# Layer 2's first 512 rows normalized in two halves, small steps with a PSUM operand, and pair transposes one chunk later

**Profile.** One profiled execution on the slowest core, in us unless ns is written; L12 is line 12 of the kernel. 1 busy time (PEld: TensorE's weight loads), 2 busy tenths in 40 slices (PEclk: granted clock), 3 DMA queues, 4 the chain that ended last, 5 costly groups with the idle time before them and its releaser, 6 DMA issues.

```text
span 1005.6 us, 7910 instructions
## 1 busy us (share of the span) xinstructions
PE 951.9 (95%) x2566; PEld 448.6 (45%) x2566; DVE 755.8 (75%) x1124; ACT 218.1 (22%) x805; POOL 173.6 (17%) x95
## 2 busy tenths in 40 slices
PE   3869999999999999999999999999969999999995
PEld 1324444444445455454554444444433444444442
DVE  2568799899977766777767777777768977887771
ACT  0354455655511101110111000000024211101101
POOL 1556577657400000000000000000012000000000
PEclk9989999999999999999999999999989999999998
DMA  9999999999999898988988999999982799999800
GB/s 235 273 340 294 314 314 319 285 265 310 286 342 276 271 296 258 273 260 270 299 248 277 316 294 298 309 307 305 312 265 86 241 333 317 309 295 291 283 0 21
DMA packets 156232, 273.68 MB, mean 272 GB/s; under 512 B 5760, under 2 KB 35360, under 8 KB 156192
## 3 DMA queue, kind: packets, MB, share of 16 engines
q1 hardware_dynamic: 81088, 137.90, 46.1%
q10 hardware_dynamic: 75040, 135.28, 43.1%
q0 software_dynamic: 64, 0.02, 0.0%
HBM read 271.07 MB, written 2.10 MB: 272 GB/s over the span
## 4 chain that ended last, share of the span: by engine, by line
PE 83%; SPq 6%; DMA 4%; DVE 4%; ACT 1%; issue 1%; POOL 0%; POOLq 0%; ACTq 0%; DVEq 0%
PE agg L699 78%; DMA raw<-in_adj 4%; SPq L232 3%; PE y L766 2%; DVE turned L539 2%; SPq L243 1%; PE y_own L782 1%; PE y_own L733 1%; PE y L764 1%; ACT projected L347 1%; DVE stats L597 0%; ACT odd L389 0%; PE own_turned L722 0%; PE rows_turned L774 0%; DVE newton L611 0%
## 5 line engine op out<-in xcount | busy, mean ns | idle before, releaser
L539 DVE STREAM_TRANSPOSE turned<-raw 128x1024 f32<-128x1024 f32 x512 | 622.7, 1234 | 204.9 <-PE agg L699 167.8
L699 PE MATMUL agg<-turned,odd 128*128 128x512 f32 x1024 | 448.6, 594 | 2.2 <-ACT odd L389 2.2
L699 PEld LDWEIGHTS agg<-turned,odd 128*128 128x128 f32 x1024 | 191.2, 191 | 227.9 <-issue 219.4
L699 PE MATMUL agg<-turned,even 128*128 128x512 f32 x512 | 230.1, 609 | 17.2 <-DVE turned L539 8.5
L699 PE MATMUL agg<-turned,projected 128*128 128x512 f32 x512 | 220.6, 592 | 0.0
L312 POOL TENSOR_TENSOR projected<-raw 128x1024 f32<-128x1024 f32 x64 | 148.9, 2361 | 98.9 <-ACT projected L347 60.4
L699 PEld LDWEIGHTS agg<-turned,even 128*128 128x128 f32 x512 | 98.8, 195 | 141.6 <-issue 114.9
L699 PEld LDWEIGHTS agg<-turned,projected 128*128 128x128 f32 x512 | 97.0, 190 | 120.5 <-issue 120.3
L347 ACT ACTIVATE projected<-projected 128x256 f32<-128x256 f32 x256 | 102.4, 401 | 16.5 <-issue 14.6
L335 POOL TENSOR_TENSOR even<-even,normed_t 128x512 f32<-128x512 f32 x8 | 10.1, 1263 | 501.7 <-ACT normed_t L425 501.7
L383 ACT ACTIVATE std<-var_eps 128x4 f32<-128x4 f32 x32 | 6.6, 205 | 219.8 <-DVE var_eps L605 219.4
(11 more groups left out here) (86 smaller groups left out, 298.5 us busy)
## 6 DMA issues: line engine op xcount, KB each, us to landing
raw<-in_adj ACTq DMA_DIRECT2D x118, 1024.0 KB, 15.4
raw<-in_adj SPq DMA_DIRECT2D x118, 1024.0 KB, 13.8
raw<-in_adj SPq DMA_DIRECT2D x20, 512.0 KB, 15.5
raw<-in_adj ACTq DMA_DIRECT2D x20, 512.0 KB, 15.3
out<-even SPq DMA_DIRECT2D x32, 64.0 KB, 13.8
even<-in_x SPq DMA_DIRECT2D x8, 128.0 KB, 12.2
even<-in_x ACTq DMA_DIRECT2D x8, 128.0 KB, 13.7
normed_t<-in_L_gnn_W SPq DMA_DIRECT2D x1, 128.0 KB, 9.3
```

The costliest lines, as they stand in the source:

```text
L539: done = nc.vector.transpose(turned[:, p % TURNED_RING].rearrange("p b (g r) -> p g b r", g=GROUPS), squares)
L699: last = nc.tensor.matmul(agg[:, k % 2, :], operand, turned[:, p % TURNED_RING, b, :], start=n == 0 and b == 0, stop=n == PAIRS - 1 and b ...
```

**Old kernel.**

| what | value |
|---|---|
| time, median of 3 runs | 1004.76 us (1004.64 to 1006.2) |
| the profiled execution's own time | 1007.46 us |
| its span in the trace | 1005.6 us |
| PE busy in the span | 951.9 us (95%) |
| DVE, ACT, POOL busy | 755.8, 218.1, 173.6 us |
| chain that ended last | PE 83%, DMA-issue queue of SP 6%, DMA 4%, DVE 4%, ACT 1% |
| DMA | 273.68 MB, mean 272 GB/s |

**Computes.**

```python
def _L2_gnn_ref(x, A, W, b, gamma, beta):
    h = A @ (x @ W) + b
    mean = jnp.mean(h, axis=0)
    var = jnp.mean((h - mean) ** 2, axis=0)
    h = gamma * (h - mean) * jax.lax.rsqrt(var + EPS) + beta
    return jnp.where(h >= 0, h, NEG_SLOPE * h)
...
x = _layernorm(x + _L0_gnn_ref(x, adj, ...), axis=-1)
x = _layernorm(x + _L1_gnn_ref(x, adj, ...), axis=-1)
x = _layernorm(x + _L2_gnn_ref(x, adj, ...), axis=-1)
x = _layernorm(x + _L3_gnn_ref(x, adj, ...), axis=-1)   # (h @ W_self + (adj @ h / deg) @ W_neigh)
```

**Modification.** The first 512 rows of layer 2 go through the stage in two halves of 256, with flags of their own, and VectorE adds their residual instead of GpSimd. The first two blocks are released to TensorE as soon as they are normed. The banks of the transposes are shared out anew: the halves take banks 0 and 1, chunk 1 bank 2, and each later chunk is transposed after the first pair of the chunk two before it. In layer 2's row norm the reciprocal and the Newton result live in PSUM (`sums`), so each of the small two-operand steps reads one operand from there; a copy brings the result to SBUF. The batch norm's shift is one instruction instead of two. The turn of pair 7 comes after both halves, and the pairs turned inside the rounds come one round later, with pairs 14 and 15 after the last. Other edits only pass the new counts and the block number on.

```diff
+        def row_half(h):
+            return slice(CHUNK // 2 * h, CHUNK // 2 * (h + 1))
+
+        def two(h):
+            return slice(2 * h, 2 * h + 2)
...
-        def unnormed(layer, c):
+        def row_bank(c, b):
+
+            return row_banks[(c + 1 if c else b // 2) % len(row_banks)]
+
+        def unnormed(layer, c, b):
             if layer == BATCHNORM:
-                return row_banks[c % len(row_banks)].rearrange("p (b d) -> p b d", b=BLOCK_SET)
-            return new[:, (CHUNKS * layer + c) % 2, :, :]
+                return row_bank(c, b)[:, columns(b)]
+            return new[:, (CHUNKS * layer + c) % 2, b, :]
...
-            for m in range(CHUNKS):
-                pool.wait_ge(leaky_done, m + 1)
+            for m in range(1, CHUNKS):
+                pool.wait_ge(leaky_done, m)
                 nc.gpsimd.tensor_tensor(even_t[:, m, :], even_t[:, m, :], normed_t[:, m % 2, :],
                                         ALU.add).then_inc(residual_added, 1)
...
+            def leaky(to, of):
+                return nc.scalar.activation(to, of, ACT.Prelu, scale=bn_scale[:, 0:1], bias=bn_shift[:, 0:1], alpha=SLOPE)
+
+            def scale_first(h):
+                act.wait_ge(bn_ready, 2)
+                leaky(normed_t[:, 0, row_half(h)], products[:, 0, row_half(h)]).then_inc(first_leaky, 1)
+
+            def root_first(h):
+                act.wait_ge(first_var, h + 1)
+                nc.scalar.activation(std[:, 0, two(h)], var_eps[:, 0, two(h)], ACT.Sqrt).then_inc(first_std, 1)
+
+            def normalize_first(h):
+                act.wait_ge(first_norm, h + 1)
+                for b in (2 * h, 2 * h + 1):
+                    done = nc.scalar.activation(odd[:, b, :], unnormed(BATCHNORM, 0, b), ACT.Identity,
+                                                scale=self_rstd[:, b:b + 1], bias=minus_mean[:, 0, b:b + 1])
+                done.then_inc(x_normed if h else first_normed, 1)
+
             def scale_products(m):
-                if m == 0:
-                    act.wait_ge(bn_ready, 2)
-                else:
-                    act.wait_ge(product_copied, CHUNKS)
-                if m >= 2:
-                    act.wait_ge(residual_added, m - 1)
-                nc.scalar.activation(normed_t[:, m % 2, :], products[:, m, :], ACT.Prelu, scale=bn_scale[:, 0:1],
-                                     bias=bn_shift[:, 0:1], alpha=SLOPE).then_inc(leaky_done, 1)
+                act.wait_ge(product_copied, CHUNKS)
+                if m == 2:
+                    act.wait_ge(first_added, 2)
+                elif m > 2:
+                    act.wait_ge(residual_added, m - 2)
+                leaky(normed_t[:, m % 2, :], products[:, m, :]).then_inc(leaky_done, 1)
...
-            scale_products(0)
+            scale_first(0)
+            scale_first(1)
             scale_products(1)
+            root_first(0)
+            normalize_first(0)
+            root_first(1)
+            scale_products(2)
+            normalize_first(1)
             load(SLABS * CHUNKS * SAGE + 3)
-            for m in range(CHUNKS):
-                root(BATCHNORM, m, m % 2)
+            for m in range(1, CHUNKS):
+                root(BATCHNORM, m)
                 if m + 2 < CHUNKS:
                     scale_products(m + 2)
                 normalize(BATCHNORM, m)
...
+            def refine(r, root_of, square, scratch, first=None):
+
+                first = r if first is None else first
+                step(nc.vector.reciprocal(first, root_of))
+                step(nc.vector.scalar_tensor_tensor(out=scratch, in0=first, scalar=-0.5, in1=square,
...
-                step(nc.vector.tensor_tensor(scratch, scratch, r, ALU.mult))
...
+                step(nc.vector.tensor_tensor(scratch, scratch, first, ALU.mult))
+                step(nc.vector.scalar_tensor_tensor(out=r, in0=scratch, scalar=1.5, in1=first,
                                                     op0=ALU.add, op1=ALU.mult))
...
             def factors(layer, c):
...
-                dve.wait_ge(std_ready, e + 1)
+                dve.wait_ge(std_ready, norm_count(layer, c))
+                if layer == BATCHNORM:
+                    row_factors(e % 2, scale_of(layer, c), slice(0, BLOCK_SET), norm_ready)
+                    return
...
+            def row_factors(parity, to, blocks, done):
+
+                count = blocks.stop - blocks.start
+                inverse, result = (sums[:, BLOCK_SET * i:BLOCK_SET * i + count] for i in range(2))
+                refine(result, std[:, parity, blocks], var_eps[:, parity, blocks], newton[:, parity, blocks], inverse)
+                nc.vector.tensor_copy(to, result)
+                nc.vector.scalar_tensor_tensor(out=minus_mean[:, parity, blocks], in0=mean_var[:, parity, blocks, 0],
+                                               scalar=-1.0, in1=result, op0=ALU.mult, op1=ALU.mult).then_inc(done, 1)
+
+            def add_first(h):
+                dve.wait_ge(first_leaky, h + 1)
+                nc.vector.tensor_tensor(even_t[:, 0, row_half(h)], even_t[:, 0, row_half(h)], normed_t[:, 0, row_half(h)],
+                                        ALU.add).then_inc(first_added, 1)
+
+            def variances_first(h):
+                dve.wait_ge(first_flipped, h + 1)
+                for b in (2 * h, 2 * h + 1):
+                    last = nc.vector.bn_stats(stats[:, 0, b, :], unnormed(BATCHNORM, 0, b))
+                step(last)
+                for b in (2 * h, 2 * h + 1):
+                    last = nc.vector.bn_aggr(mean_var[:, 0, b, :], stats[:, 0, b, :])
+                step(last)
+                nc.vector.tensor_scalar(var_eps[:, 0, two(h)], mean_var[:, 0, two(h), 1], EPS, None,
+                                        ALU.add).then_inc(first_var, 1)
+
+            def factors_first(h):
+                dve.wait_ge(first_std, h + 1)
+                row_factors(0, self_rstd[:, two(h)], two(h), first_norm)
...
             dve.wait_ge(bn_ready, 1)
-            step(nc.vector.tensor_tensor(bn_shift[:, :], bn_mean[:, :], bn_scale[:, :], ALU.mult))
-            nc.vector.tensor_tensor(bn_shift[:, :], bn_shift[:, :], beta2[:, :], ALU.add).then_inc(bn_ready, 1)
+            nc.vector.scalar_tensor_tensor(out=bn_shift[:, :], in0=bn_mean[:, :], scalar=bn_scale[:, 0:1], in1=beta2[:, :],
+                                           op0=ALU.mult, op1=ALU.add).then_inc(bn_ready, 1)
+            add_first(0)
+            add_first(1)
+            variances_first(0)
+            factors_first(0)
+            variances_first(1)
+            factors_first(1)
             turn(SAGE, 0, TURNED_RING - 1)
-            for m in range(CHUNKS):
-                dve.wait_ge(rows_flipped, m + 1)
+            for m in range(1, CHUNKS):
+                dve.wait_ge(rows_flipped, m)
                 statistics(BATCHNORM, m)
                 variances(BATCHNORM, m)
-                if m:
-                    turn(SAGE, 0, TURNED_RING + m - 1)
+                if m > 1:
+                    turn(SAGE, 0, TURNED_RING + m - 2)
                 factors(BATCHNORM, m)
+            turn(SAGE, 0, PAIRS - 2)
             turn(SAGE, 0, PAIRS - 1)
...
                             pe.wait_ge(x_loaded[m // BLOCK_SET][at % BLOCK_SET // 2], LOAD)
                         elif layer == BATCHNORM:
                             pe.wait_ge(projected_copied, m + 1)
+                        elif layer == SAGE and at < 2:
+                            pe.wait_ge(first_normed, 1)
                         else:
                             pe.wait_ge(x_normed, CHUNKS * (layer - 1) + m + 1)
...
+            def flip_first(h):
+                pe.wait_ge(first_added, h + 1)
+                for b in (2 * h, 2 * h + 1):
+                    last = nc.tensor.transpose(row_bank(0, b)[:, columns(b)], even_t[:, 0, columns(b)], ident[:, :])
+                last.then_inc(first_flipped, 1)
+
             def flip_products(m):
-                pe.wait_ge(residual_added, m + 1)
-                if m >= len(row_banks):
+                pe.wait_ge(residual_added, m)
+                if m == 2:
+                    pe.wait_ge(first_normed, 1)
+                elif m > 2:
                     pe.wait_ge(x_normed, CHUNKS * BATCHNORM + m - len(row_banks) + 1)
                 for b in range(BLOCK_SET):
-                    last = nc.tensor.transpose(row_banks[m % len(row_banks)][:, columns(b)], even_t[:, m, columns(b)],
-                                               ident[:, :])
+                    last = nc.tensor.transpose(row_bank(m, b)[:, columns(b)], even_t[:, m, columns(b)], ident[:, :])
                 last.then_inc(rows_flipped, 1)
...
-            for m in range(len(row_banks)):
-                flip_products(m)
+            flip_first(0)
+            flip_first(1)
+            flip_products(1)
             for n in range(PAIRS):
                 multiply(SAGE, 0, n)
-                m = n // 2 + len(row_banks)
+                m = n // 2 + 2
```

(50 more changed lines are left out.)

**Predicted.** TensorE, gapless in layer 3, was taken to wait before it for layer 2's serial normalization chain. Pair 2 moving about 3.5 us, the loop's end about 3.4, all reaching the end, gave 1001.3 us from 1004.76, range 1000.2 to 1003.3.

**Outcome.** The edit hardly moved the run time (-0.41%).

Over 20 runs each, the kernel before took 1008.39 us (median; 1004.64 to 1012.47) and the changed kernel 1003.85 us (999.82 to 1011.46). The ratio is 0.9959 with a 95% interval of 0.9946 to 0.9972: faster by 0.41%, some 4.1 us. The three runs of the kernel before that were known ahead (1004.76 us) lay at the fast edge of its 20.

The account below looks back on a forecast made before the run.

Parts of the forecast that it names:

- The level: Whole kernel: predicted time 1001.3 us, range 1000.2 to 1003.3; faster 0.79, within 0.2% 0.16, slower 0.05.
- That the stage's gain reaches the end: Layer 3's aggregation: TensorE is gapless from 800 to 985 us, so all of about 3.4 us reaches the end.
- The next slab's load: Layer 3's slabs: the next load starts some 6 us later, long before it is needed.
- Pair 0 some 3.8 us earlier: First chunk: pair 0 starts near 750 instead of 753.84 us; savings 0.2, 0.9, 1.0 and about 2.2, cost 0.4.
- Pair 2 some 3.5 us earlier: Chunk 1: VectorE reaches it after both halves, so pair 2 moves by about 3.5 us.
- The stall ends with a PSUM operand: VectorE's loop: the 1.07 us two-operand step beside GpSimd's add loses its stall, 0.9 of the 4.31 us period.
- The floor of 4.15 us per round: Loop: TensorE's 3.5 us per chunk plus about 0.66 of transposes lets the period fall only to about 4.15.
- The other side that I named: Stage before layer 3: stall stays, copy lengthens every round, late turns stall TensorE; 1005.3 us, no separate chance given.
- The copy: VectorE's rounds: a copy of 0.2 us comes; the other side says it lengthens every round.

**Why the prediction was wrong in its level and too small in its size.**

**The main cause.** Two things held VectorE up in the stage between layers 2 and 3, measured here from the last batch-norm statistics to the first own product of layer 3, in one profile of each kernel. The change removes both. First, VectorE stood 3.45 us in front of the turn of pair 8 while the ring slot was still held by pair 0, with chunk 1's normalization queued behind it. Second, in chunk 0 and in four of the rounds behind it one small two-operand step took 1.06 to 1.22 us instead of 0.16, because it waited for GpSimd's residual add. Turning the pairs one round later, alone, shortened the stage from 44.69 to 41.43 us; operands in PSUM, alone, to 42.74; both together to 39.99. The whole change reaches 39.93, so the halves of the first chunk, its add on VectorE, the later turn of pair 7, the new order of the transposes and the merged shift together bring 0.06 us on top, which one profile each does not tell from nothing. That is a balance: with the first chunk whole the change takes 40.75 us, so the halves win 0.82 there and the rest of these costs 0.76. Without the PSUM operand the two together do harm: the change with its steps back in SBUF takes 43.54 us, where the late turns alone reach 41.43. In a kernel where the turns stay in their old places the rest of the change does help, since with the halves pair 0 frees its slot before VectorE comes to the turn: with PSUM operands and old turns the stage is 42.74 us without the rest of the change and 40.85 with it. The late turns and the halves are two remedies for the same wait. Behind the stage TensorE was busy for 178 of 178 us, so the gain reached the end: 1003.85 against 1008.39 us, ratio 0.9959 (0.9946 to 0.9972).

**The level, which failed.** I put the time at 1001.3 us with a range to 1003.3, as the known time of 1004.76 us less 3.4. That 1004.76 was the median of three runs; over 20 runs the kernel before took 1008.39 us, so the sum started 3.6 us too low. This is the step that put the forecast off. The same 3.4 us less would have been 1005.0, and the changed kernel took 1003.85. The profiled execution's 1007.46 us, known beforehand, was a sign of it. The range allowed for an error of the mechanism and hardly for the scatter of the code ahead of the stage, where eight profiled executions of the same code reached the stage 3.48 us apart (740.14 to 743.62 us).

**That the stage's gain reaches the end: right.** From the first own product to the end of the span are 218.88 us before and 218.94 us after. The next slab's load, forecast some 6 us later, was issued 6.5 us later counted from the batch-norm statistics, and TensorE did not wait for it.

**Pair 0 some 3.8 us earlier: right in size, wrong in worth.** I summed this from the shorter add, the step no longer held and the half-sized work, and made it the base of the 3.4 us. It starts 3.56 us earlier after the batch-norm statistics (8.25 against 11.81 us). The difference is near the 0.35 us by which GpSimd's add held the first half's variance step (0.52 us instead of 0.17), for which the sum had no term. But the kernel with whole first chunk, late turns and PSUM operands starts pair 0 2.86 us later than the changed one and needs 39.99 us all the same. The changed kernel's early pairs ran at the lower of TensorE's two levels, 1.2 GHz (granted clock 0.50 over pair 0, which took 3.75 us against 2.82 at 0.67 in the kernel that started later), and it still had chunk 2's transposes to make between pair 0 and pair 1.

**Pair 2 some 3.5 us earlier: right in size by luck, for a reason left out.** It came 3.8 us earlier (18.74 us after the batch-norm statistics before, 14.95 now, by its first weight load, which before starts 0.03 us ahead of the row shown). The timelines, before and changed:

```profile
760.80 1.95 PE L699 MATMUL agg<-turned,odd 128*128 128x512 f32 x4 [1.68 <-ACT odd L389]
```

```profile
755.38 0.32 PEld L782 LDWEIGHTS agg<-turned,odd 128*128 128x128 f32 x2 [0.53 <-ACT odd L408]
```

I put that to the shorter work of the first chunk and treated the later turns as neutral. The wait of 3.45 us that they remove stood in the profile of the kernel before, as the idle time of one VectorE transpose, and the forecast did not count it. This is the step that failed in the mechanism: the late turns alone shortened the stage by 3.26 us and brought pair 2 2.4 us earlier.

**The stall ends with a PSUM operand: right.** The step takes 0.16 us with GpSimd's add running, and 1.06 us again when the operand is put back in SBUF; that put back alone took the stage from 39.93 to 43.54 us. The Trainium skill, page "SBUF — State Buffer", section "Who interferes with whom", says that a VectorE instruction with two SBUF inputs contends with a GpSimd instruction that reads SBUF, and that one with at most one SBUF input, outside the two-port modes, does not. This case's traces agree: in the kernel with the operand back in SBUF the held step ends at 760.83 us and the add at 760.81, and with the operand in PSUM the step, started inside an add, takes 0.16 us.

**The floor of 4.15 us per round: the term that was mis-sized.** The rounds fell from 4.31 to 3.87 us. I took 1.75 us per pair and 0.66 for a chunk's transposes; gapless they are 1.72 and 0.44 (3.44 for two pairs and 0.44 in the chain of waits). The 0.66 is the length of a row whose end overlaps the next pair, which starts 0.50 us after it, and TensorE had come to it after a wait of 0.17 us. Timeline of the kernel before:

```profile
762.92 0.66 PE L796 MATMUL rows_turned<-ident,even 128*128 128x128 f32 x4 [0.17 <-POOL even L335]
...
763.42 3.66 PE L699 MATMUL agg<-turned,odd 128*128 128x512 f32 x8
```

Behind pair 2 the changed kernel gains another 0.97 us on the way to the first own product. The forecast let the end move no further than pair 2, though its own floor would have saved 0.16 us in each of the four rounds that were held.

**The other side that I named, that the stall stays and the late turns stall TensorE: neither happened.** Taken alone the late turns are the larger gain (3.26 against 1.95 us); taken out of the finished change the PSUM operand is the larger loss (3.61 against 0.92). The copy, named there too, lengthens the set of small steps by 0.09 us.

**What to carry to other kernels.**

Before costing the work of a serial stage, read the idle brackets of the engine that carries it: an instruction that waits for a ring slot blocks everything behind it in its queue, and moving it one round later can return most of the wait (here 3.26 of 3.45 us). When two losses hide behind one another, try each alone and both together, since undoing one part of the finished change showed 0.92 us for the late turns where they alone were worth 3.26. An earlier first matmul is worth only what can follow it without a gap: between two kernels here 2.86 us at the first pair came to 0.06 us at the end.

**What the runs showed of the hardware.**

Reading one operand from PSUM cost next to nothing: the steps took 0.15 to 0.17 us either way, and with the copy the set from the reciprocal to minus_mean's start lengthened from 0.76 us (758.24 to 759.00, kernel before) to 0.85 (756.27 to 757.12, changed).

The wait for GpSimd also hit a step with a single tensor input in SBUF, which the change left there. Timeline of the changed kernel:

```profile
745.16 1.26 POOL L353 TENSOR_TENSOR even<-even,normed_t 128x512 f32<-128x512 f32 x1 [483.10 <-ACT normed_t L438]
...
745.94 0.52 DVE L691 TENSOR_SCALAR var_eps<-mean_var 128x2 f32<-128x2 f32 x1
```

It takes 0.17 us elsewhere and here ends at 746.46, with the add's end at 746.42. The same section of the Trainium skill's page "SBUF — State Buffer" names `tensor_scalar` among the operations that can take the shared ports in a two-port mode; the trace agrees, in that the step ended 0.04 us after the add. The reciprocals (0.15 us) and the turns (1.24 us, one from 749.83 while an add ran from 749.65 to 750.92) were not stretched.
